# Third pair's queries and keys made during the first row maxima, its rotation handed to GpSimd and the DMA queue directly, and weight loads cut into pieces: a fused attention and mixture-of-experts layer on one Trainium2 core

## The chip, the cores and the metric

The kernel runs on one core of one Trainium2 chip. The metric is device time in microseconds (us), the median of several executions. Engine names are those of the profile: PE (TensorE), DVE (VectorE), ACT (ScalarE), POOL (GpSimd), SP (SyncE, which here does nothing but issue DMAs; "SPq" marks its queue).

## The reference: what is computed

Input x is 4 x 1024 tokens of 128 channels in bf16. There are 16 heads of 64 channels.

```python
q, k, v = x @ Wq.T + bq, x @ Wk.T + bk, x @ Wv.T + bv       # split into 16 heads
q, k = q * cos + rotate_half(q) * sin, k * cos + rotate_half(k) * sin
attn = softmax(q @ k.T / 8)                                 # 1024 x 1024 for each batch and head
x = layernorm(x + (attn @ v) @ Wo.T + bo)
shared = silu(x @ w1.T) * (x @ w2.T) @ w3.T                 # hidden 512
gates = sigmoid(x @ router.T) * mask_of_top_2(sigmoid(...) + expert_bias)
routed = sum over 8 experts of (silu(h1) * h2 * gate) @ w3[e]
out = layernorm(x + shared + routed)
```

## The kernel before

All engines' programs are written out by hand, each with its own instruction order, and joined by semaphores. There are 4 batches x 16 heads = 64 heads, counted by `g`. Two heads share a 128-channel block, a pair, counted by `n = g // 2` from 0 (so the "third pair" is n = 2, heads 4 and 5). After the 64 heads comes the feed-forward part, which the change does not touch but for two semaphore counts.

**One head.** For each of 8 blocks of 128 queries, PE computes a 128 x 1024 block of scores into a two-slot PSUM `ring` (`score_mm`, L472) and DVE takes the negated row maximum of it (`row_max`, L877). Eight such maxima are turned by a DMA transpose on SP's queue (`turn_maxima`, L369) and written as one more row of the augmented queries (`maxima`, L363). Then PE computes the scores again, transposed and with the maximum already subtracted, in 16 pieces of 128 x 512 (`score`, L602), ACT takes the exponential (L1159), and PE multiplies with the values (`product`, L500). The maxima run ahead of the exponentials: block `m = 8 * g + u + LEAD` (LEAD = 14) is computed by `next_scores(g, u)` amid head g, so 14 blocks, `for m in range(LEAD)`, stand before head 0. This stretch is called the opening below.

**One pair's queries and keys.** PE projects them (`qk_mm`, L480; `v_mm`, L486 for values) into one of three slots of `pE`, which the exponentials' inputs share, and ACT moves them out (L1111, L1106). `odd_products(g)` is the table of which projection stands after which of the 16 score pieces of head g. `entry`, `e_full` and `e_done` count the uses of the slots. POOL adds the bias (`bias`, L1211), multiplies with the cosine (`rotate_cos`, L1218) and, once SP has swapped the halves by DMA (`swap_biased`, L408, issuing L351), with the sine (`rotate_sin`, L1222), and adds the two (`rotate_add`, L1229). SP spreads the result into the augmented tensors (`spread_next`, L403, issuing L357 and L359). Each step waits for the consumer of the pair before: ACT may not write the queries of pair n over those of pair n - 1 in `qk_raw` until `rope_done` says that pair n - 1 is rotated.

Pairs 0 and 1 are special: their queries and keys are projected before the first maxima (`qk_pro`, L507), with 1024 columns and the bias added by ACT in one instruction. Pair 2 goes the ordinary way, but all its parts stand in head 0. SP's program is one queue in order: for each head it does `spread_next`, `turn_maxima`, `turn_over` (the transpose of the finished output of a pair, L394), `maxima`, `swap_biased`, and in heads 0 to 3 `load_later`, which loads what the feed-forward part needs (`raw_w`, `xtok`, `wo` and small tensors).

## Time and profile before

| what | value |
|---|---|
| median of 3 runs (870.3 to 873.02) | 870.95 us |
| the profiled execution, its own time | 872.65 us |
| its span, first to last instruction | 870.9 us |
| mean granted TensorE clock | 0.983 of full speed |
| opening, heads, feed-forward part | until 31, 31 to 661, from 661 us |
| busy share of the span: PE, DVE, ACT, POOL | 97%, 90%, 80%, 72% |
| DVE busy from 200 to 300 us | 98.56 of 100 us |

The profile gives for each instruction its start and duration and, in brackets, how long its engine stood idle before it and what ended that. Instructions that follow one another on an engine in the same form are merged ("x14"). A duration of PE is modelled, so PE's start times say more than its busy share. "PEclk" is the granted clock: 1.00 is 2.4 GHz, 0.50 is 1.2 GHz.

### The profile page before, as it was taken

To read this page: it belongs to the slowest core of one execution; us is meant where nothing else is said; L and a number is where in the kernel's file an instruction comes from. 1 tells how busy PE (TensorE), PEld (TensorE's weight loads), DVE (VectorE), ACT (ScalarE), POOL (GpSimd) and SP (SyncE) were. 2 spreads that over 40 slices of the span, in tenths; PEclk is the share of its full clock that TensorE was granted. 3 is DMA by queue.
4 is the path that set the end of the run, shared out by engine and by line. 5 is a ranking of instruction groups with operands and counts; after the bars stand their busy time and mean duration, and the time that the engine had idled before them with its cause. 6 is when DMAs were issued, how large, how long until landed. Compare 5 with 4: busy or idle time off the path is not lost.

```text
span 870.9 us, 20816 instructions
## 1 busy us (share of the span) xinstructions
PE 843.2 (97%) x8062; PEld 528.0 (61%) x8062; DVE 786.7 (90%) x1131; ACT 693.9 (80%) x1430; POOL 630.6 (72%) x399
## 2 busy tenths in 40 slices
PE   5979999999999999999999999999998999999997
PEld 1345555555555555555555555555565888888886
DVE  8969999999999999999999999999987767778876
ACT  3579999999999999999999999999997333333230
POOL 4578988888798888888889898887751555434454
PEclk7789999999999999999999999999999999999999
DMA  5153333333333333333333243333312323332233
GB/s 146 46 148 92 78 71 71 67 66 78 84 74 76 65 76 69 65 69 82 82 68 77 65 77 67 66 77 78 66 37 54 98 98 111 110 101 64 71 109 122
DMA packets 80100, 70.07 MB, mean 80 GB/s; under 512 B 53570, under 2 KB 58050, under 8 KB 79874
## 3 DMA queue, kind: packets, MB, share of 16 engines
q1 hardware_dynamic: 80002, 68.74, 32.4%
q8 instruction: 64, 1.05, 0.5%
q14 instruction: 34, 0.28, 0.1%
HBM read 22.99 MB, written 2.23 MB: 29 GB/s over the span
## 4 chain that ended last, share of the span: by engine, by line
POOL 44%; PE 26%; issue 18%; DVE 6%; DMA 3%; ACT 1%; SPq 1%; POOLq 0%; DVEq 0%; ACTq 0%
POOL qk_rope L1229 13%; POOL qk_cos L1218 13%; POOL qk_swap L1222 7%; POOL qk_raw L1211 7%; PE ring L764 5%; PE pE L764 5%; PE pO L798 4%; PE pE L798 4%; POOL stage L1205 3%; PE pE L602 2%; DVE nmax L877 2%; PE ring L472 2%; PE ring L573 1%; PE pO L500 1%; DMA nmax_t<-nmax 1%
## 5 line engine op out<-in xcount | busy, mean ns | idle before, releaser
L877 DVE TENSOR_REDUCE nmax<-ring 128x1 bf16<-128x1024 f32 x512 | 599.9, 1219 | 20.8 <-PE ring L472 13.4
L1159 ACT ACTIVATE prob<-pE 128x512 bf16<-128x512 f32 x1024 | 558.3, 710 | 11.3 <-PE pE L602 10.2
L602 PE MATMUL pE<-qk_aug 128*128 128x512 bf16 x1024 | 355.0, 382 | 7.4 <-ACT qk_raw L1111 3.4
L472 PE MATMUL ring<-qk_aug 128*128 128x512 bf16 x1024 | 312.1, 387 | 5.1 <-DVE qk_aug L868 2.4
L500 PEld LDWEIGHTS pO<-vt,prob 128*128 128x128 bf16 x4096 | 209.0, 98 | 121.4 <-ACT o_sum L1120 11.9
L500 PE MATMUL pO<-vt,prob 128*128 128x65 bf16 x4096 | 245.1, 194 | 0.4 <-ACT o_sum L1120 0.4
L1222 POOL TENSOR_TENSOR qk_swap<-qk_swap,sin 128x1024 bf16<-128x1024 bf16 x62 | 131.6, 2123 | 70.0 <-DMA qk_swap<-qk_raw 69.8
L602 PEld LDWEIGHTS pE<-qk_aug 128*128 128x128 bf16 x1024 | 99.2, 97 | 101.6 <-ACT prob L1159 44.4
L1218 POOL TENSOR_TENSOR qk_cos<-qk_raw,cos 128x1024 bf16<-128x1024 bf16 x62 | 131.7, 2124 | 9.0
L1229 POOL TENSOR_TENSOR qk_rope<-qk_cos,qk_swap 128x1024 bf16<-128x1024 bf16 x62 | 131.6, 2124 | 7.2 <-POOL qk_swap L1222 5.3
L472 PEld LDWEIGHTS ring<-qk_aug 128*128 128x128 bf16 x1024 | 87.1, 98 | 55.0 <-DVE nmax L877 14.0
L1111 ACT ACTIVATE qk_raw<-pE 128x512 bf16<-128x512 f32 x120 | 85.3, 711 | 4.4 <-POOL qk_rope L1229 3.5
L1205 POOL TENSOR_TENSOR stage<-o_sum,recip 128x512 bf16<-128x512 f32 x64 | 66.8, 1043 | 15.7 <-DVE recip L887 15.7
L1150 ACT ACTIVATE prob<-ring 128x512 f32<-128x512 f32 x48 | 28.6, 597 | 58.7 <-PE ring L764 58.7
L1211 POOL TENSOR_SCALAR qk_raw<-qk_raw,bqk 128x1024 bf16<-128x1024 bf16 x60 | 67.3, 1122 | 4.4 <-ACT qk_raw L1111 4.4
L1150 ACT ACTIVATE prob<-pE 128x512 f32<-128x512 f32 x48 | 28.7, 597 | 51.3 <-PE pE L764 51.3
L1306 POOL TENSOR_TENSOR qk_aug<-qk_aug,arena 128x512 f32<-128x512 f32 x16 | 20.0, 1288 | 40.2 <-DMA arena<-gates 40.2
L1120 ACT ACTIVATE o_sum<-pO 128x260 f32<-128x260 f32 x95 | 47.4, 499 | 0.1
L480 PE MATMUL pE<-xT,wqkv 128*128 128x512 bf16 x120 | 46.6, 388 | 0.0
L764 PE MATMUL pE<-x1T,w_hi 128*128 128x512 f32 x96 | 42.2, 439 | 2.6 <-ACT prob L1150 1.3
L764 PE MATMUL ring<-x1T,w_hi 128*128 128x512 f32 x96 | 42.6, 443 | 0.6 <-DVE raw_w L986 0.6
L1106 ACT ACTIVATE vt<-pE 128x512 bf16<-128x512 f32 x62 | 42.9, 692 | 0.0
(171 smaller groups left out, 792.9 us busy)
## 6 DMA issues: line engine op xcount, KB each, us to landing
arena<-gates SPq DMA_DIRECT2D x64, 256.0 KB, 5.3
qk_aug<-qk_rope SPq DMA_DIRECT2D x126, 128.0 KB, 2.3
qk_swap<-qk_raw SPq DMA_DIRECT2D x124, 128.0 KB, 2.3
out_dram<-sum SPq DMA_DIRECT2D x7, 256.0 KB, 2.3
raw_w<-in_w_upT SPq DMA_DIRECT2D x4, 384.0 KB, 3.4
qk_aug<-nmax_t SPq DMA_DIRECT2D x64, 2.0 KB
xtok<-in_xtok SPq DMA_DIRECT2D x1, 1024.0 KB
nmax_t<-nmax SPq DMA_TRANSPOSE x63, 2.3
```

The source lines that it names most:

```text
L472: mm = pe.matmul(ring[:, r, half * 512:half * 512 + 512], q_aug[:, par, h, q * P:q * P + P], k_aug[:, par, h, half * 512:half * 512 + 512] ...
L500: mm = pe.matmul(o_view[:, q, :], prob[:, kt, q * P:q * P + P], vt[:, par, kt, h, :], start=(kt == 0 and q == 0), stop=(kt == KT - 1), ski ...
L602: pe.matmul(pE[:, at % SLOTS, :], k_aug[:, g // 2 % 2, g % 2, s % 8 * P:s % 8 * P + P], q_aug[:, g // 2 % 2, g % 2, s // 8 * HALF:s // 8 * ...
L764: mm = pe.matmul(H[c % 2][k], (w_hi, w_lo)[part][:, b, :], x1T[:, G % 2, :], start=(part == 0), stop=(part == 1))
L877: dve.tensor_reduce(nmax[:, hp, q:q + 1], ring[:, r, :], AX.X, ALU.max, negate=True).then_inc(max_done, 1)
L1111: act.activation(qk_raw[:, k, half * 512:half * 512 + 512], pE[:, slot, :], ACT.Copy).then_inc(e_done, 1)
L1159: act.activation(prob[:, s % PBUF, :], pE[:, at % SLOTS, :], ACT.Exp, scale=SCALE).then_inc(e_done, 1)
L1205: pool.tensor_tensor(to, o_sum[:, hp, :, 0:DH], recip[:, hp, :].unsqueeze(2).to_broadcast([P, KT, DH]), ALU.mult).then_inc(scaled, 1)
L1211: pool.tensor_scalar(qk_raw[:, k, :], qk_raw[:, k, :], bqk[:, k, n % PAIRS:n % PAIRS + 1], 1.0, ALU.add, ALU.mult).then_inc(biased[k], 1)
L1218: pool.tensor_tensor(qk_cos[:, k, :], qk_raw[:, k, :], cos[:], ALU.mult).then_inc(cos_done[k], 1)
L1222: pool.tensor_tensor(qk_swap[:, k, :], qk_swap[:, k, :], sin[:], ALU.mult).then_inc(sin_done[k], 1)
L1229: pool.tensor_tensor(qk_rope[:, k, :], qk_cos[:, k, :], qk_swap[:, k, :], ALU.add).then_inc(rope_done[k], 1)
```

## The change

Six projections leave the table of heads 0 and 1 (four 512-column parts of pair 2's queries and keys in head 0, pair 1's two halves of values in heads 0 and 1). They are made in the opening instead, between its score blocks, each as one unit of 1024 columns with one ACT instruction of 1024 columns behind it; for queries and keys that instruction adds the bias. The number of slot uses before head 0, `PRO_ENTRIES`, goes from 6 to 9. The turning of head 0's maxima on PE stands one block earlier. POOL no longer adds a bias for pair 2 and takes both cosines of it straight behind pair 1's rotation; it no longer fills the row of ones of the odd head, which ACT does before its first other work. SP issues pair 2's swaps around pair 1's spread, before head 0's loop, and no longer in it. `load_later` moves from heads 0 to 3 to heads 4 to 19, with eight pieces of `raw_w` instead of four, and four of `xtok` instead of one.

```diff
-PRO_ENTRIES = 6
+PRO_ENTRIES = 9
+KEYS_AT, QUERIES_AT = (None, 4, 7), (None, 5, 8)
...
     if g == 0:
-        found.update({0: [("q", 0, 2)], 2: [("q", 1, 2)], 4: [("k", 0, 2)], 6: [("k", 1, 2)], 10: [("v", 0, 1)]})
-    elif g % 2 == 0:
+        return found
+    if g % 2 == 0:
...
-        if n + 1 < NB * PAIRS:
+        if n and n + 1 < NB * PAIRS:
             found[12] = [("v", 1, n + 1)]
...
             def load_later(t):
-                part = slice(t * NBLK // 2, (t + 1) * NBLK // 2)
-                sp.dma_start(raw_w[:, part, :], a["w_upT"][:, part, :]).then_inc(ld_w, 16)
-                for to, name in ([(xtok, "xtok")], [(wo, "woT"), (bo, "bo"), (bvT, "bvT")], [(raw_rw, "rwT"), (ebias, "ebias")],
-                                 [(order, "order")])[t]:
-                    sp.dma_start(to[:], a[name]).then_inc(ld_b, 16)
+                if t < 8:
+                    part = slice(t * NBLK // 4, (t + 1) * NBLK // 4)
+                    sp.dma_start(raw_w[:, part, :], a["w_upT"][:, part, :]).then_inc(ld_w, 16)
+                elif t < 12:
+                    part = slice((t - 8) * NT // 4, (t - 7) * NT // 4)
+                    sp.dma_start(xtok[:, part, :], a["xtok"][:, part, :]).then_inc(ld_b, 16)
+                else:
+                    for to, name in ([(wo, "woT")], [(bo, "bo"), (bvT, "bvT")], [(raw_rw, "rwT"), (ebias, "ebias")],
+                                     [(order, "order")])[t - 12]:
+                        sp.dma_start(to[:], a[name]).then_inc(ld_b, 16)
...
+            sp.wait_ge(rope_done[1], 1)
+            sp.wait_ge(e_done, KEYS_AT[2])
+            swap(1)
             spread_next(1, 0, 0)
+            sp.wait_ge(e_done, QUERIES_AT[2])
+            swap(0)
...
-                if g == 0:
-                    swap_biased(2, 0)
-                if g % 2 == 0 and n + 2 < NB * PAIRS:
+                if g and g % 2 == 0 and n + 2 < NB * PAIRS:
                     swap_biased(n + 2, 1)
...
-                if g < 4:
-                    load_later(g)
+                if 4 <= g < 20:
+                    load_later(g - 4)
...
             for m in range(LEAD):
-                if m == KT + 2:
+                if m == 2:
+                    pe.wait_ge(e_done, QUERIES_AT[1])
+                    for half in range(2):
+                        mm = v_half(pE[:, half, :], half, 0, 1)
+                    mm.then_inc(e_full, 1)
+                if m == 4:
+                    pe.wait_ge(e_done, KEYS_AT[2] - 1)
+                    qk_pro(wk[:, 2 * P:3 * P], (pE[:, 0, :], pE[:, 1, :])).then_inc(e_full, 1)
+                if m == 6:
+                    pe.wait_ge(e_done, QUERIES_AT[2] - 1)
+                    qk_pro(wq[:, 2 * P:3 * P], (pE[:, 0, :], pE[:, 1, :])).then_inc(e_full, 1)
+                if m == KT + 1:
...
+            act.wait_ge(consts, 2)
+            for par in range(2):
+                act.wait_ge(memz[par], 1)
+            act.activation(k_aug[MROW[1]:MROW[1] + 1, :, 1, :], ones[:, 0:1].unsqueeze(2).to_broadcast([1, 2, S]),
+                           ACT.Copy).then_inc(aug_zero, 1)
...
+            act.wait_ge(e_full, QUERIES_AT[1] + 1)
+            act.activation(vt[:, 1, :, :, 0:DH], pE[:, 0:2, :].rearrange("p a (k h c) -> p (a k) h c", k=4, h=2),
+                           ACT.Copy).then_inc(e_done, 1)
+            for k in (1, 0):
+                act.wait_ge(cos_done[k], 1)
+                act.wait_ge(swap_in[k], 32)
+                act.wait_ge(e_full, (QUERIES_AT, KEYS_AT)[k][2])
+                act.activation(qk_raw[:, k, :].rearrange("p (a s) -> p a s", a=2), pE[:, 0:2, :], ACT.Identity,
+                               bias=bqk[:, k, 2:3]).then_inc(e_done, 1)
...
-            pool.memset(k_aug[MROW[1]:MROW[1] + 1, :, 1, :], 1.0).then_inc(aug_zero, 1)
...
                 if g == 0:
-                    bias(n, 0)
-                    rotate_cos(n, 0)
-                if g % 2 == 0:
+                    for k in (0, 1):
+                        rotate_cos(2, k)
+                    for k in (1, 0):
+                        rotate_sin(2, k)
+                        rotate_add(2, k)
+                elif g % 2 == 0:
```

PE's program in the opening, from the second pair of score matmuls (m = 1, the row that waits for `e_done`) to the fifth (m = 4), before:

```order
L472 MATMUL ring<-qk_aug 128x512 [waits e_done]
L472 MATMUL ring<-qk_aug 128x512
L472 MATMUL ring<-qk_aug 128x512 [waits max_done]
L472 MATMUL ring<-qk_aug 128x512
L472 MATMUL ring<-qk_aug 128x512 [waits max_done]
L472 MATMUL ring<-qk_aug 128x512
L472 MATMUL ring<-qk_aug 128x512 [waits max_done]
L472 MATMUL ring<-qk_aug 128x512
```

and the same place of the changed kernel, whose line numbers are 12 higher:

```order
L484 MATMUL ring<-qk_aug 128x512 [waits e_done]
L484 MATMUL ring<-qk_aug 128x512
L498 MATMUL pE<-wqkv,xT 128x128 [waits e_done]
L498 MATMUL pE<-wqkv,xT 128x128 x7
L484 MATMUL ring<-qk_aug 128x512 [waits max_done]
L484 MATMUL ring<-qk_aug 128x512
L484 MATMUL ring<-qk_aug 128x512 [waits max_done]
L484 MATMUL ring<-qk_aug 128x512
L519 MATMUL pE<-xT,wqkv 128x512 [waits e_done]
L519 MATMUL pE<-xT,wqkv 128x512
L484 MATMUL ring<-qk_aug 128x512 [waits max_done]
L484 MATMUL ring<-qk_aug 128x512
```

Pair 1's values now stand between m = 1 and m = 2, pair 2's keys between m = 3 and m = 4; its queries stand in the same way before m = 6.

SP's queue from the write of head 0's maxima (`qk_aug<-nmax_t`) into head 1, before:

```order
L363 DMA qk_aug<-nmax_t 1x8x128 [waits e_done]
...
L369 DMA_TRANSPOSE nmax_t<-nmax 128x128 [waits mrow_in,max_done]
L363 DMA qk_aug<-nmax_t 1x8x128 [waits max_turned]
L351 DMA qk_swap<-qk_raw 64x1024 [waits q_biased,rope_q_done]
L351 DMA qk_swap<-qk_raw 64x1024
L351 DMA qk_swap<-qk_raw 64x1024 [waits k_biased,rope_k_done]
L351 DMA qk_swap<-qk_raw 64x1024
L386 DMA raw_w<-in_w_upT 128x768
L389 DMA xtok<-in_xtok 128x4096
L369 DMA_TRANSPOSE nmax_t<-nmax 128x128 [waits mrow_in,max_done]
L363 DMA qk_aug<-nmax_t 1x8x128 [waits max_turned]
```

(The "..." stands for pair 1's two spreads.) The same stretch in the changed kernel, where the line numbers are 3 higher:

```order
L366 DMA qk_aug<-nmax_t 1x8x128 [waits e_done]
L354 DMA qk_swap<-qk_raw 64x1024 [waits e_done,rope_k_done]
L354 DMA qk_swap<-qk_raw 64x1024
...
L354 DMA qk_swap<-qk_raw 64x1024 [waits e_done]
L354 DMA qk_swap<-qk_raw 64x1024
...
L372 DMA_TRANSPOSE nmax_t<-nmax 128x128 [waits mrow_in,max_done]
L366 DMA qk_aug<-nmax_t 1x8x128 [waits max_turned]
L372 DMA_TRANSPOSE nmax_t<-nmax 128x128 [waits mrow_in,max_done]
L366 DMA qk_aug<-nmax_t 1x8x128 [waits max_turned]
```

(The two "..." stand for pair 1's first and second spread.) Nothing stands any more between the write of head 1's maxima and the transpose of head 2's; the swaps have moved ahead of both.

ACT's program in head 0 (L1159 is the exponential), before:

```order
L1104 ACTIVATE nmax_t<-pE 8x128 [waits e_full]
L1159 ACTIVATE prob<-pE 128x512 [waits e_full]
L1111 ACTIVATE qk_raw<-pE 128x512 [waits e_full,rope_q_done]
L1159 ACTIVATE prob<-pE 128x512 [waits e_full] x2
L1111 ACTIVATE qk_raw<-pE 128x512 [waits e_full]
L1159 ACTIVATE prob<-pE 128x512 [waits e_full] x2
```

and after, from the last instruction of the opening that was there before:

```order
L1160 ACTIVATE qk_raw<-pE,bqk 128x1024 [waits e_full]
L1163 ACTIVATE vt<-pE 128x16x64 [waits e_full]
L1170 ACTIVATE qk_raw<-pE,bqk 128x1024 [waits e_full,swap_k_in,cos_k_done]
L1170 ACTIVATE qk_raw<-pE,bqk 128x1024 [waits e_full,swap_q_in,cos_q_done]
L1120 ACTIVATE nmax_t<-pE 8x128 [waits e_full]
L1189 ACTIVATE prob<-pE 128x512 [waits e_full] x11
```

The moves out of PSUM for pair 2 now stand before head 0's maxima, as three long instructions, and head 0's exponentials follow one another.

## Rows read from the trace of the kernel before

**Rows 1.** Busy time by stretch: opening, and middle of the heads.
```profile
14.50:29.60 15.10, 13.17 (x28) 1.89 (x27) 15.10 (x14) 0.27 (x1) 14.28 (x7) 0.50 0.38 104
...
200.00:300.00 100.00, 100.00 (x1054) 55.74 (x1053) 98.56 (x99) 100.00 (x212) 86.31 (x51) 1.00 0.34 74
```

**Rows 2.** Timeline of DVE, the same block of two successive pairs: start, duration, instruction.
```profile
314.70 7.04 DVE L877 TENSOR_REDUCE nmax<-ring 128x1 bf16<-128x1024 f32 x6
...
334.15 2.36 DVE L877 TENSOR_REDUCE nmax<-ring 128x1 bf16<-128x1024 f32 x2
```

**Rows 3.** Timeline of DVE, 14 to 91 us: each idle time of it.
```profile
14.57 16.48 DVE L877 TENSOR_REDUCE nmax<-ring 128x1 bf16<-128x1024 f32 x14
31.96 1.23 DVE L877 TENSOR_REDUCE nmax<-ring 128x1 bf16<-128x1024 f32 x1 [0.91 <-PE ring L472]
33.46 1.23 DVE L877 TENSOR_REDUCE nmax<-ring 128x1 bf16<-128x1024 f32 x1 [0.27 <-PE ring L472]
35.00 6.98 DVE L877 TENSOR_REDUCE nmax<-ring 128x1 bf16<-128x1024 f32 x6 [0.31 <-PE ring L472]
42.31 1.23 DVE L877 TENSOR_REDUCE nmax<-ring 128x1 bf16<-128x1024 f32 x1 [0.33 <-PE ring L472]
...
48.95 1.23 DVE L877 TENSOR_REDUCE nmax<-ring 128x1 bf16<-128x1024 f32 x1 [3.90 <-PE ring L472]
51.74 1.23 DVE L877 TENSOR_REDUCE nmax<-ring 128x1 bf16<-128x1024 f32 x1 [1.57 <-PE ring L472]
53.49 4.90 DVE L877 TENSOR_REDUCE nmax<-ring 128x1 bf16<-128x1024 f32 x4 [0.52 <-PE ring L472]
...
59.88 6.89 DVE L877 TENSOR_REDUCE nmax<-ring 128x1 bf16<-128x1024 f32 x6 [1.38 <-PE ring L472]
...
69.61 1.23 DVE L877 TENSOR_REDUCE nmax<-ring 128x1 bf16<-128x1024 f32 x1 [0.52 <-PE ring L472]
...
90.20 1.23 DVE L877 TENSOR_REDUCE nmax<-ring 128x1 bf16<-128x1024 f32 x1 [1.35 <-PE ring L472]
```

**Rows 4.** Timeline of PE: three scores, in heads 1, 5 and 13.
```profile
47.45 0.61 PE L602 MATMUL pE<-qk_aug 128*128 128x512 bf16 x1 [3.45 <-ACT qk_raw L1111]
...
89.34 0.39 PE L602 MATMUL pE<-qk_aug 128*128 128x512 bf16 x1 [1.19 <-DMA qk_aug<-nmax_t]
...
167.46 0.38 PE L602 MATMUL pE<-qk_aug 128*128 128x512 bf16 x1
```

**Rows 5.** Timeline of POOL until 47 us.
```profile
14.77 1.79 POOL L1239 MEMSET qk_aug<- 1x2048 bf16 x1 [8.01 <-issue]
...
24.95 4.19 POOL L1229 TENSOR_TENSOR qk_rope<-qk_cos,qk_swap 128x1024 bf16<-128x1024 bf16 x2
...
44.65 2.12 POOL L1229 TENSOR_TENSOR qk_rope<-qk_cos,qk_swap 128x1024 bf16<-128x1024 bf16 x1 [0.17 <-POOL qk_swap L1222]
```

**Rows 6.** Timeline of SP's DMA issues: start, duration, instruction.
```profile
39.34 9.69 SPq L351 DMA_DIRECT2D qk_swap<-qk_raw  x4
...
50.27 1.19 SPq L369 DMA_TRANSPOSE nmax_t<-nmax  x1
...
80.96 0.35 SPq L386 DMA_DIRECT2D raw_w<-in_w_upT  x1
...
164.01 0.69 SPq L363 DMA_DIRECT2D qk_aug<-nmax_t  x1
```

**Rows 7.** Timeline of PE in the opening.
```profile
8.67 0.63 PE L486 MATMUL pE<-wqkv,xT 128*128 128x128 bf16 x8 [0.44 <-ACT qk_swap L1129]
...
18.21 2.17 PE L472 MATMUL ring<-qk_aug 128*128 128x512 bf16 x4 [0.19 <-DVE nmax L877]
```

**Rows 8.** Timeline of ACT in the opening: its last 1024-column move.
```profile
11.26 1.12 ACT L1140 ACTIVATE qk_raw<-pE,bqk 128x1024 bf16<-128x1024 f32 x1
```

**Rows 9.** The page, part 6: KB each, median us from issue to landing.
```profile
qk_aug<-qk_rope SPq DMA_DIRECT2D x126, 128.0 KB, 2.3
```

**Rows 10.** The first reader of `raw_w`: count, duration ns, first and last start.
```profile
L1277 POOL CAST w_hi<-raw_w x1: 2744/2744/2744, 634.9 to 634.9; 128x3072 fp32r<-128x3072 f32 x1
```

More of the change, by code:

```diff
@@ L374, in _ @@
                 sp.wait_ge(aug0, 2 * k + 2)
-                sp.wait_ge(e_done, PRO_ENTRIES - 1 - k)
+                sp.wait_ge(e_done, (QUERIES_AT, KEYS_AT)[k][1])
                 swap(k)
@@ L535, in _ @@
                 if m == 1:
-                    pe.wait_ge(e_done, PRO_ENTRIES - 2)
+                    pe.wait_ge(e_done, KEYS_AT[1])
                 elif m == 0:
@@ L542, in _ @@
                 if m == 0:
-                    pe.wait_ge(aug_zero, 1)
+                    pe.wait_ge(aug_zero, 2)
                     pe.wait_ge(aug0, 4)
                 if m == KT:
-                    pe.wait_ge(aug_zero, 2)
                     pe.wait_ge(aug_in[1], 32)
@@ L552, in fixed_row @@
             def fixed_row():
-                pe.wait_ge(ld_b, 112)
+                pe.wait_ge(ld_b, 160)
                 pe.wait_ge(bvb_done, 1)
@@ L640, in even_head @@
                 score(g, 0)
-                if g == 0:
-                    projections(g, 0)
                 product(g - 1, 1, 5)
@@ L646, in even_head @@
                 score(g, 2)
-                if g == 0:
-                    projections(g, 2)
                 product(g - 1, 1, 6, 7)
@@ L652, in even_head @@
                 score(g, 4)
-                if g == 0:
-                    projections(g, 4)
                 score(g, 5)
@@ L676, in even_head @@
                 score(g, 10)
-                if g == 0:
-                    projections(g, 10)
                 if g == NB * NH - 2:
@@ L889, in split_router @@
             def split_router():
-                dve.wait_ge(ld_b, 112)
+                dve.wait_ge(ld_b, 160)
                 dve.tensor_copy(rw[:, 0, :], raw_rw[:]).then_inc(r_split, 1)
@@ L1131, in _ @@
             act.wait_ge(e_full, 3)
-            act.wait_ge(consts, 2)
             act.activation(vt[:, 0, :, :, 0:DH], pE[:, 0:2, :].rearrange("p a (k h c) -> p (a k) h c", k=4, h=2),
@@ L1216, in rotate_cos @@
                     pool.wait_ge(rope_done[k], n - 1)
-                    pool.wait_ge(biased[k], n - 1)
+                if n == 2:
+                    pool.wait_ge(e_done, (QUERIES_AT, KEYS_AT)[k][2])
+                elif n > 2:
+                    pool.wait_ge(biased[k], n - 2)
                 pool.tensor_tensor(qk_cos[:, k, :], qk_raw[:, k, :], cos[:], ALU.mult).then_inc(cos_done[k], 1)
@@ L1244, in _ @@
             for k in (1, 0):
-                pool.wait_ge(e_done, PRO_ENTRIES - 1 - k)
+                pool.wait_ge(e_done, (QUERIES_AT, KEYS_AT)[k][1])
                 rotate_cos(1, k)
@@ L1271, in _ @@
                     rotate_cos(n + 1, 0)
-            pool.wait_ge(ld_b, 112)
+            pool.wait_ge(ld_b, 160)
             pool.tensor_copy(bvb[:], bvT[:].unsqueeze(2).to_broadcast([P, PAIRS, P])).then_inc(bvb_done, 1)
@@ L1275, in _ @@
             scale(NB * NH - 5, 1)
-            pool.wait_ge(ld_w, 64)
+            pool.wait_ge(ld_w, 128)
             pool.tensor_copy(w_hi[:], raw_w[:]).then_inc(w_split, 1)
```

4 lines of the change are left out of this document (1 added, 3 removed).

## The prediction

> **What bounds the kernel now.** I read the page first. PE is busy 97% of the span and DVE 90%, but the share of PE is modelled and says little, so the table by stretch comes next: in the middle of the heads DVE works 98.56 of 100 us at full PE clock [rows 1]. The timeline of DVE tells the same: one block's maximum starts at 314.70 and the same block of the next pair at 334.15 [rows 2], so a pair costs 19.45 us, and DVE's 16 maxima with their few copies fill it. DVE sets the end there, and nothing that other engines save is worth anything. What can be won is where DVE waits. Its idle times are listed in [rows 3]. The opening has none: 14 maxima in 16.48 us, 1.177 each. From there to 91 us they are 0.91, 0.27, 0.31, 0.33, 3.90, 1.57, 0.52, 1.38, 0.52 and 1.35, together 11.06 us. As a check: from the maximum at 31.96 to the same block of the next pair at 59.88 are 27.92 us, 8.47 above a pair's 19.45, and the gaps in between sum to 8.28.
>
> Three causes stand behind them. (1) Head 0's start: PE at half clock has projections among the scores. (2) Head 1: PE stands still for 3.45 us until ACT has moved out the first half of the fourth pair's queries [rows 4], and ACT was itself held until POOL had rotated the third pair's queries, at 44.65 + 2.12 = 46.77 [rows 5]. The clock fell to half meanwhile (the next score lasts 0.61 us and not 0.38 [rows 4]), which gives the 1.57 and 0.52 behind the 3.90. (3) Head 2: SP's queue stood in the swap of the third pair's keys, four issues stretched over 9.69 us from 39.34, so the transpose of head 2's maxima went out at 50.27 [rows 6], with a 1 MB load right ahead of it; the 1.38 follows. The 0.52 and 1.35 come at heads 3 and 5, where again a head's maxima arrive late behind loads (PE waits 1.19 for them at 89.34 [rows 4]).
>
> **The opening gets work: +1.1 us.** A block is two matmuls of 512 columns; at the opening's 1.2 GHz (granted 0.50 [rows 1]) they take 0.85 us. Two blocks last from 18.21 to 20.38 [rows 7], DVE reaches the second of them, its sixth maximum, at 14.57 + 5 x 1.177 = 20.45. So PE idles 1.177 - 0.85 = 0.32 us a block, and has 0.1 spare beyond it. The values cost PE 0.63 (the row at 8.67 is pair 0's [rows 7]), so DVE is 0.63 - 0.42 = 0.2 late; keys and queries 0.85 each, 0.43 late each. Sum 1.1. From below it is 0 (all in PE's idle time, or the clock rises as PE gets denser), from above the whole 2.3 of inserted matmuls. ACT has been idle since 12.38 [rows 8] and moves each out in 1.12, before the next insertion two blocks (2.35 us) later wants the slots. The earlier turn of head 0's maxima I put at nothing: one 128-column matmul under the 0.32 of idle time. ACT's new row of ones is 2048 columns on one partition. No row shows it; from two of its 1024-column moves [rows 8] it would be 2.2 us, from POOL's fill of that same row 1.8 [rows 5]. It lies in the time in which ACT waits for the first projection. If it were not covered, ACT's early moves would slip by some tenths, which DVE's additions ahead of the first maximum would feel only in part: 0 to 0.4, taken as 0.
>
> **Head 0 loses its projections: -0.9.** Its first three gaps are 1.49. Afterwards two scores (0.85 at half clock) still stand ahead of each block, so the first is 0.85 - 0.42 = 0.43 late and the second, on the edge of full clock, by half of that: 0.6 is left.
>
> **The POOL wait goes: -7.3.** POOL starts 1.85 us earlier (the 1.79 fill and its wait are gone), so pair 1's rotation ends at 29.14 - 1.85 = 27.3 [rows 5]. Then two cosines (4.19, the price of two of any of these [rows 5]) to 31.5, the keys' sine to 33.6, the sum. The sum waits until pair 1's two spreads have landed: SP has 8 issues after 27.3, at about 0.6 each (0.35 to 0.69 for single ones [rows 6]) until 32.2, and the last lands some 2 us later (2.3 [rows 9]), 34.2. Keys are done at 36.3, queries at 40.6. ACT needs that at head 1's second score. PE, which lives on the slots that ACT empties, came to a stand at 47.45 - 3.45 = 44.0 [rows 4], so ACT's need lay a few scores ahead of it, at 42 to 43. So 1 us or more is spare, and POOL's bias for pair 2 is gone besides. With no wait in SP's queue, the transpose of head 2's maxima goes when they are ready, some 4 us ahead of need. Of the gaps 3.90, 1.57, 0.52 and 1.38, together 7.37, the 0.1 that even a quiet pair shows at this place stays. What is late next: head 1's own maxima, behind SP's 8 issues. They end at 32.2, and the maxima are not complete until some 35, so I add 0.2 and no more.
>
> **The loads move: -1.6 and +1.0.** Heads 3 and 5 lose loads from their queue: 0.52 and 1.35 less what stays (0.3) is 1.6. Heads 4 to 19 get them. The trouble spot is the odd head: SP does spread, transpose, output transpose and maxima in one row, and the piece is issued ahead of all that. In a quiet pair the write of head 13's maxima is issued at 164.01 [rows 6], lands at 166.3 if it takes the 2.3 of a spread [rows 9], and the score starts at 167.46 [rows 4]: 1.2 us spare. An issue costs 0.6 or less (0.35 in [rows 6]), and half a `raw_w` load perhaps 0.5 on the rings. That is hidden, except when something else is late too. Six odd heads get a heavy piece; I price a third of them at 0.5, 1.0 in all. From above it is 0.7 each, 4.2; from below 0. Even heads have more room and cost nothing.
>
> A rule of the Trainium skill speaks against cutting the loads: "DMA: Bandwidth & Descriptors", section "Bandwidth", wants DMAs of 1 MiB or more, and its section "Anatomy of one DMA" gives each a fixed 2.0 us. By that the 7 additional DMAs would be 14 us of transfer. The trace has no reader who would feel it, as `raw_w` is first read at 634.9 [rows 10]; the sum stands without this sentence.
>
> **Sum.** 1.1 - 0.9 - 7.3 + 0.2 - 1.6 + 1.0 = -7.5 us against the profiled 872.65, 865.15. That execution was 1.70 above the median of 870.95, so the median would be 863.45; I say 863.4. Nothing later than head 20 moves, and a pair stays at 19.45.
>
> **The rivals.**
> - *The pieces cost more.* With 4.2 for them and 2.3 for the opening the gain shrinks to 3.1: 867.9. For it: head 5 was 1.19 late behind one `raw_w` load. Against: that load was twice the size, with a second DMA behind it.
> - *The wait comes back at head 1.* POOL's sum hangs on spreads, SP's queue and the order keys before queries, while ACT wants the queries. If their end is not 40.6 but 45, PE waits some 3 us again and the clock falls again with it: gain 3.5 to 4, 867.3. For it: my chain for POOL has only 1 to 2 us of room. Against: all its steps have measured durations.
> - *The change doesn't do what it says.* The steady heads might have run on slack gathered anywhere, so that the time won is lost in heads 3 to 20: 870 to 871. Against it: DVE's 19.45 has no slack to give back.
> - *Slower.* Every piece, at even heads too, holds back that head's maxima as at head 5. 16 x 1.19 = 19.0 more, against 8.5 won elsewhere (1.1 - 0.9 - 7.3 + 0.2 - 1.6), gives 881.5. It decides from 0.53 us a piece. Against: the even head's maxima are issued after the wait for DVE, by when the piece is out. The skill's rule above would add to this one, if the transfers and not the issues delayed the maxima.
>
> **How the numbers follow.** The forecast (gain 5 to 10) has 0.73, dear pieces 0.10, the wait at head 1 0.07, no effect 0.04, slower 0.06. The forecast's own range is 861 to 866: from all 11.06 gone at no price (859.9, held unlikely) to prices near their upper ends. To leave out no more than 2 in 10 I reach to 867.6 above and 860.8 below. 0.3% is 2.6 us, about what a measurement of this kernel can tell. Faster by more than that: the forecast and nearly all of the next two, 0.87. Same: 0.07, no effect and the far end of dear pieces. Slower: 0.06.
>
> **What the new profile would show.** DVE's 14 opening maxima over 17 to 18 us, with gaps of 0.2 to 0.5 behind the three insertions. Three ACT moves of about 1.1 us between 16 and 24 us. Head 0 to head 2 with no PE gap above 1 us and the clock at full from 34 us on. The distance between the same block of pairs 1 and 2 (formerly 27.92) below 21. POOL's rotation of the third pair done near 41. Pair after pair 19.45 to 19.9 in heads 4 to 19. Wrong would be: a wait of ACT for `qk_rope` in head 1; a PE wait for maxima at each odd head from 7 to 17; or an opening above 18.8 us.

## The result, and the profile after

| | kernel before | changed kernel |
|---|---|---|
| median of 6 runs each | 870.73 us (870.1 to 873.02) | 863.48 us (862.06 to 865.37) |
| profiled execution, own time / span | 872.65 / 870.9 us | 863.33 / 861.5 us |
| mean granted TensorE clock in it | 0.983 | 0.994 |

The ratio is 0.9914, 95% interval 0.9897 to 0.9930: 870.95 x 0.0086 = 7.5 us less, between 6.1 and 9.0. Forecast were 863.4 us and a gain of 7.5 us.

The profiled executions lie 9.32 us apart, more than the medians. The profile of before had a slower opening than most of its executions; the part on the spare matmuls shows that.

DVE's timeline of the changed kernel, from the first maximum to 99 us: start, duration, instruction, in brackets the idle time before it. The answer to [rows 3].

```profile
14.73 4.71 DVE L893 TENSOR_REDUCE nmax<-ring 128x1 bf16<-128x1024 f32 x4
19.91 21.72 DVE L893 TENSOR_REDUCE nmax<-ring 128x1 bf16<-128x1024 f32 x19 [0.48 <-PE ring L484]
...
50.04 6.96 DVE L893 TENSOR_REDUCE nmax<-ring 128x1 bf16<-128x1024 f32 x6
...
69.41 7.05 DVE L893 TENSOR_REDUCE nmax<-ring 128x1 bf16<-128x1024 f32 x6
...
88.87 7.05 DVE L893 TENSOR_REDUCE nmax<-ring 128x1 bf16<-128x1024 f32 x6
...
98.64 1.23 DVE L893 TENSOR_REDUCE nmax<-ring 128x1 bf16<-128x1024 f32 x1 [0.39 <-PE ring L484]
```

Of the ten gaps before 91 us, together 11.06 us, none is left. One of 0.48 is new: it stands behind the keys, inserted before the fifth block. The block that began at 59.88 begins at 50.04, and from it a pair takes 19.37 and 19.46 us.

The table by stretch of the changed kernel (us from:to, length, busy PE, PEld, DVE, ACT, POOL, granted clock, DMA share, GB/s). Its first row answers to that of [rows 1].

```profile
14.50:29.60 15.10, 10.82 (x39) 3.03 (x38) 14.62 (x14) 3.52 (x4) 14.58 (x8) 0.77 0.51 135
29.60:47.50 17.90, 17.46 (x167) 9.29 (x166) 17.90 (x17) 16.12 (x33) 12.60 (x8) 1.00 0.19 42
```

POOL's and ACT's timelines of the same run, at the place where [rows 5] has POOL's end of the third pair's queries at 46.77:

```profile
27.52 4.20 POOL L1251 TENSOR_TENSOR qk_cos<-qk_raw,cos 128x1024 bf16<-128x1024 bf16 x2
31.67 2.12 POOL L1255 TENSOR_TENSOR qk_swap<-qk_swap,sin 128x1024 bf16<-128x1024 bf16 x1
33.96 2.12 POOL L1262 TENSOR_TENSOR qk_rope<-qk_cos,qk_swap 128x1024 bf16<-128x1024 bf16 x1 [0.17 <-DMA qk_aug<-qk_aug]
36.04 2.12 POOL L1255 TENSOR_TENSOR qk_swap<-qk_swap,sin 128x1024 bf16<-128x1024 bf16 x1
38.33 2.12 POOL L1262 TENSOR_TENSOR qk_rope<-qk_cos,qk_swap 128x1024 bf16<-128x1024 bf16 x1 [0.17 <-POOL qk_swap L1255]
```
```profile
3.44 1.91 ACT L1144 ACTIVATE qk_aug<-ones 1x2048 bf16<-1x2048 bf16 x1 [1.23 <-DVE nmax L864]
5.92 1.11 ACT L1148 ACTIVATE qk_swap<-ring,b_f 128x1024 bf16<-128x1024 f32 x1 [0.58 <-DVE b_f L869]
...
41.11 0.62 ACT L1127 ACTIVATE qk_raw<-pE 128x512 bf16<-128x512 f32 x1
```

POOL ends the queries at 40.45, ACT takes the next ones at 41.11 and waits for nothing. The row of ones costs ACT 1.91 us, in its idle time: behind it ACT still stands idle for 0.58 us before the first projection's move. So the estimate of 2.2 was high, and the row did stay covered.

### The profile page after: what moved, and what is told of

Read it like the earlier page. It is cut to its first block, busy times and chain, and to the rows that moved or that the text cites. A ratio compares the mean times of both kernels' runs of the same rounds, so it can differ in the third digit from the quotient of the medians.

```text
span 861.5 us, 20817 instructions
## 1 busy us (share of the span) xinstructions
PE 836.5 (97%) x8062; PEld 527.9 (61%) x8062; DVE 785.6 (91%) x1131; ACT 695.7 (81%) x1428; POOL 626.3 (73%) x396
## 4 chain that ended last, share of the span: by engine, by line
PE 42%; POOL 33%; issue 13%; DVE 6%; DMA 3%; ACT 2%; SPq 1%; POOLq 0%; DVEq 0%; ACTq 0%
POOL qk_rope L1262 10%; POOL qk_cos L1251 10%; PE pE L626 8%; PE ring L484 7%; POOL qk_swap L1255 6%; POOL qk_raw L1241 5%; PE ring L780 5%; PE pE L780 5%; PE pO L512 4%; PE pO L814 4%; PE pE L814 4%; POOL stage L1235 3%; DVE nmax L893 2%; DMA qk_aug<-qk_aug 2%; ACT prob L1189 2%
## 5 line engine op out<-in xcount | busy, mean ns | idle before, releaser
L484 PE MATMUL ring<-qk_aug 128*128 128x512 bf16 x1024 | 306.2, 381 | 7.5 <-DVE nmax L893 3.8
L1251 POOL TENSOR_TENSOR qk_cos<-qk_raw,cos 128x1024 bf16<-128x1024 bf16 x62 | 131.5, 2123 | 16.7 <-DVE qk_rope L888 8.0
L1127 ACT ACTIVATE qk_raw<-pE 128x512 bf16<-128x512 f32 x116 | 82.6, 712 | 0.0
L1241 POOL TENSOR_SCALAR qk_raw<-qk_raw,bqk 128x1024 bf16<-128x1024 bf16 x58 | 64.9, 1118 | 4.8 <-ACT qk_raw L1127 4.8
L492 PE MATMUL pE<-xT,wqkv 128*128 128x512 bf16 x116 | 44.3, 382 | 0.0
```

The lines of the kernel that those rows point to most:

```text
L484: mm = pe.matmul(ring[:, r, half * 512:half * 512 + 512], q_aug[:, par, h, q * P:q * P + P], k_aug[:, par, h, half * 512:half * 512 + 512] ...
L1127: act.activation(qk_raw[:, k, half * 512:half * 512 + 512], pE[:, slot, :], ACT.Copy).then_inc(e_done, 1)
L1241: pool.tensor_scalar(qk_raw[:, k, :], qk_raw[:, k, :], bqk[:, k, n % PAIRS:n % PAIRS + 1], 1.0, ALU.add, ALU.mult).then_inc(biased[k], 1)
L1251: pool.tensor_tensor(qk_cos[:, k, :], qk_raw[:, k, :], cos[:], ALU.mult).then_inc(cos_done[k], 1)
```

## The experiments

Each ran beside the kernel before on the same chip. Medians are comparable only between kernels that ran together, so the ratio to the kernel before is used for all other comparisons. The changed kernel's is 0.9914 (the first ratio below), and 0.9895 (0.9877 to 0.9913; the second) when it was run again beside the last three edits. What happened in heads 0 to 5 is read from profiles, one for each kernel. "The block of 50.04" and the like name a maximum by its start in the changed kernel's profile.

**The loads back where they were.** The changed kernel with `load_later` of the kernel before (four `raw_w` loads and one of `xtok`) at its old place.

```diff
-                if 4 <= g < 20:
-                    load_later(g - 4)
+                if g < 4:
+                    load_later(g)
```

> The changed kernel with the weight loads put back as they were (heads 0 to 3, four raw_w loads, xtok whole); everything else stays changed. Theory A (the swaps' place on SP's queue and POOL's start carry the gain; the loads only cost heads 2, 3 and 5): head 2's maxima come a little late behind the 1 MB load, heads 3 and 5 wait 0.4 and 1.2 us as before, so 2 to 3 us slower than the changed kernel, 865.5 to 866.5 us. Rival L (the loads beside the maxima were the main trouble): the 1 MB load alone brings back a wait of 3 us or more at head 2, 868 us or above.

Measured: 864.04 us (863.04 to 866.64), ratio 0.9909 (0.9890 to 0.9928). No loss against 0.9914. The waits of DVE from 31 to 100 us in its profile (who waits for whom: total us, times, longest):

```profile
DVE nmax L888 <- PE ring L479: 1.6, 2, 1.3
```

The 1.3 is head 5, the 1.35 of [rows 3] again. Head 2 has nothing to wait for, although 1 MB goes out at 37.71 us, as SP's issues show:

```profile
37.71 0.42 SPq L392 DMA_DIRECT2D xtok<-in_xtok  x1
42.81 1.12 SPq L372 DMA_TRANSPOSE nmax_t<-nmax  x1
45.04 0.69 SPq L366 DMA_DIRECT2D qk_aug<-nmax_t  x1
```

The transpose of its maxima leaves at 42.81, not at 50.27 as in [rows 6] (43.12 in the changed kernel), and what waits for its landing goes out at 45.04. So rival L fell. Theory A had the place right at head 5 and the sum wrong: it expected 2 to 3 us, and the wait cost nothing that the medians show.

**The loads alone moved.** The kernel before with the changed `load_later` (sixteen steps) at its new place.

```diff
-                if g < 4:
-                    load_later(g)
+                if 4 <= g < 20:
+                    load_later(g - 4)
```

> The kernel before with the loads alone moved (heads 4 to 19, in pieces). Theory A: the wait of 3.45 us in head 1 and the half clock behind it stay; head 2's maxima turn in 2.3 us instead of 6.6, so of the gap of 1.38 about 1.1 goes, and 1.6 at heads 3 and 5; the pieces cost 0.5 to 1.0: 868.5 us (2.0 to 2.5 below the kernel before). Rival L: most of the gain is here, 866 us or less.

Measured: 872.37 us (870.48 to 874.88), ratio 1.0003 (0.9991 to 1.0015). The expected 2 to 2.5 us are not there. DVE's timeline of it, head 1:

```profile
47.95 1.23 DVE L882 TENSOR_REDUCE nmax<-ring 128x1 bf16<-128x1024 f32 x1 [4.08 <-PE ring L477]
50.75 1.23 DVE L882 TENSOR_REDUCE nmax<-ring 128x1 bf16<-128x1024 f32 x1 [1.57 <-PE ring L477]
```

The wait of head 1 is untouched, while the gaps of 1.38, 0.52 and 1.35 of [rows 3] are gone, 3.25 us together. As much came back later. Waits of DVE from 91 to 650 us, first this kernel, then the kernel before:

```profile
DVE nmax L882 <- PE ring L477: 6.5, 10, 1.4
```
```profile
DVE nmax L877 <- PE ring L472: 3.7, 6, 1.4
```

The 3.7 still counts the 1.35 of [rows 3], since the maximum behind it (90.20) runs across 91 us. Without it the kernel before has 2.35 us in five gaps, so 4.2 more stand here. The changed kernel has 3.5 there in its first profile and 5.4 in its second, so a difference of 2 us of such gaps arises between two executions of one program, and what part of the 4.2 is the loads' doing is open. By this kernel's median the loads' move is worth 0.3 us on the side of a loss, give or take 1.0 (871 x 0.0012). The experiment before this one agrees, less sharply.

**The third pair's swaps behind head 1's maxima.** In the changed kernel:

```diff
-            sp.wait_ge(rope_done[1], 1)
-            sp.wait_ge(e_done, KEYS_AT[2])
-            swap(1)
             spread_next(1, 0, 0)
-            sp.wait_ge(e_done, QUERIES_AT[2])
-            swap(0)
...
+                if g == 0:
+                    sp.wait_ge(rope_done[1], 1)
+                    sp.wait_ge(e_done, KEYS_AT[2])
+                    swap(1)
+                    sp.wait_ge(e_done, QUERIES_AT[2])
+                    swap(0)
```

> The changed kernel with the third pair's two swaps issued behind head 1's maxima, where they stood before, and all else changed. Theory A: the swaps go out near 37 us and land from 39.3 on, POOL's rotation of that pair ends near 47 instead of 40.5, ACT and PE wait 5 to 6 us in head 1 and the PE clock falls with them: 6 to 7 us slower than the changed kernel, 869.5 to 870.5 us. Rival P (what counts is that the projections left head 0 and POOL has no bias to add; where SP issues the swaps is of no weight): within 1 us of the changed kernel, 863 to 864.5 us.

Measured: 875.54 us (872.52 to 876.66), ratio 1.0037 (1.0025 to 1.0050), slower than the kernel before. POOL's timeline and PE's waits from 28 to 110 us:

```profile
39.09 2.13 POOL L1256 TENSOR_TENSOR qk_swap<-qk_swap,sin 128x1024 bf16<-128x1024 bf16 x1 [7.55 <-DMA qk_swap<-qk_raw]
...
45.73 2.11 POOL L1263 TENSOR_TENSOR qk_rope<-qk_cos,qk_swap 128x1024 bf16<-128x1024 bf16 x1 [0.17 <-POOL qk_swap L1256]
```
```profile
PE pE L627 <- ACT qk_raw L1128: 7.3, 1, 7.3
```

POOL sits 7.55 us for the swapped halves and ends the queries at 47.84; ACT holds PE for 7.3. In the changed kernel ACT wants the queries at 41, not at 43 as before, since head 1 itself starts earlier. The projections are out of head 0 here too, POOL has no bias to add and starts just as early, and all the gain is gone and 3 us more. The edit costs 1.0037 - 0.9914 = 0.0123, or 10.7 of 871 us (12.4 by the second ratio). Rival P fell. Theory A had the mechanism and undersized it by some 4 us: it took 5 to 6 us of wait for 7.3, and in DVE's gaps that wait (7.71) and the 1.57 and 0.48 of half clock behind it are 9.8.

Not all of this is the swaps' place. The changed kernel rotates the keys first, and the kernel before took the queries first. With late swaps that order matters: the keys' sine and addition, from 39.09 to 43.45, stand ahead of the queries'. Queries first would have ended near 43.5 (an estimate from these rows: 47.84 less the keys' 4.36), and ACT, idle from 40.47, would have waited some 3 us and not 7.4. No run has late swaps with queries first, so the 10.7 us are the price of both together.

**Spare matmuls in the opening.** The kernel before with the same three groups of matmuls before blocks 2, 4 and 6, their results unread.

```diff
             for m in range(LEAD):
+                if m == 2:
+                    pe.wait_ge(e_done, PRO_ENTRIES - 1)
+                    for half in range(2):
+                        v_half(pE[:, half, :], half, 0, 1)
+                if m == 4:
+                    qk_pro(wk[:, 2 * P:3 * P], (pE[:, 0, :], pE[:, 1, :]))
+                if m == 6:
+                    qk_pro(wq[:, 2 * P:3 * P], (pE[:, 0, :], pE[:, 1, :]))
```

> The kernel before with the same three groups of projection matmuls put into the opening whose results nobody reads (ACT moves nothing out, head 0's own projections stay): only PE's density in the opening changes. Theory C (denser matmuls raise PE's clock inside the opening, which pays for them): granted clock clearly above 0.50 between 14.5 and 29.6 us, maxima 1.13 instead of 1.18 us apart after it rises, the 17th maximum at or before 35.0 us (it would be 34.0 to 34.5), total 0.5 to 1.0 below the kernel before. Rival D (the terms of the prediction: each group delays DVE, clock stays at half): the 17th maximum 1.1 us later, near 36.1, total 1 us above the kernel before.

Measured: 872.63 us (870.64 to 873.51), ratio 0.9999 (0.9988 to 1.0010). The opening's stretch:

```profile
14.50:29.60 15.10, 10.16 (x40) 3.03 (x39) 15.10 (x15) 0.41 (x2) 14.29 (x7) 0.89 0.39 104
```

DVE has no gap there (15.10 of 15.10), and the 17th maximum begins at 33.54 instead of 35.00. So in the profile the insertion cost nothing, as theory C has it, and rival D (the prediction's own term) fell. But theory C's total gain is not seen either, though the clock did rise: over their whole span the eleven executions of this kernel had a granted clock of 0.990 to 0.998, the 29 of the kernel before beside them 0.986 to 0.994. The load experiment above shows why little was to be won. It has the opening of the kernel before instruction for instruction, and yet its 17th maximum is at 33.82. Its mean clock from 14.5 to 29.6 us was 0.79 and not the 0.50 of [rows 1]. The moment at which the clock rises differs from execution to execution, and the profile of before was an unlucky one, by about 1.2 us (35.00 - 33.82). Its clock over the span, 0.983, says the same: of the 47 executions of the kernel before that ran beside the experiments, three were at 0.983 or below.

**Forty more pieces.** Behind each of heads 20 to 59, one `raw_w` piece of 192 KB is loaded once more.

```diff
+                if 20 <= g < 60:
+                    sp.wait_ge(ld_w, (8 + g - 20) * 16)
+                    part = slice(g % 8 * NBLK // 4, (g % 8 + 1) * NBLK // 4)
+                    sp.dma_start(raw_w[:, part, :], a["w_upT"][:, part, :]).then_inc(ld_w, 16)
```

> The changed kernel with 40 more loads of one raw_w piece each (the same data again), one behind each of heads 20 to 59. Prices a piece. Theory S (the prediction's price: every third piece at an odd head finds something else late and costs 0.5 us): 20 odd heads give +3.3, 866.8 us. Theory N (what the two load experiments suggest: a piece of 192 KB is hidden in SP's spare time): within 0.8 us of the changed kernel. Theory U (the rival 'slower'): 0.5 us or more for each piece, +20 us.

Measured: 867.22 us (865.11 to 869.38), ratio 0.9933 (0.9915 to 0.9950). That is 1.7 us above the changed kernel's 0.9914 and 3.3 above its 0.9895, the first with overlapping intervals, the second with intervals 0.0002 apart; divided by forty that is 0.04 to 0.08 us a piece. Theory U (0.5 a piece) fell. S (3.3 us in all) and N (under 0.8) cannot be told apart. Its profile has something else: in head 1, which is the changed kernel's to the instruction, POOL's addition waited.

```profile
35.48 2.12 POOL L1266 TENSOR_TENSOR qk_rope<-qk_cos,qk_swap 128x1024 bf16<-128x1024 bf16 x1 [1.61 <-DMA qk_aug<-qk_aug]
```

The spread's last issue began only 0.08 us later than in the changed kernel's profile (31.96 and 31.88), but it landed 1.4 us later (POOL waited 0.17 there), and ACT and PE then stood 1.4 and 1.3 us. The chain of POOL has so little room that a late landing shows. This wait has nothing to do with the forty pieces, so the price of a piece may be lower still.

**The row of ones on POOL again.** The changed kernel with the `memset` of the kernel before on POOL, and PE's wait for it at block 8.

```diff
-            act.activation(k_aug[MROW[1]:MROW[1] + 1, :, 1, :], ones[:, 0:1].unsqueeze(2).to_broadcast([1, 2, S]),
-                           ACT.Copy).then_inc(aug_zero, 1)
...
             pool.wait_ge(rope0_whole, 2)
+            pool.wait_ge(memz[0], 1)
+            pool.memset(k_aug[MROW[1]:MROW[1] + 1, :, 1, :], 1.0).then_inc(aug_zero, 1)
+            pool.wait_ge(aug_zero, 2)
```

> The changed kernel with the row of ones filled by POOL again, ahead of pair 1's cosines, and not by ACT. POOL's chain shifts by 1.8 us. In the changed kernel's trace POOL ends the third pair's queries at 40.45 us and ACT moves the next queries at 41.11, 0.66 us apart. Theory A: that spare is used up, ACT waits 1.1 to 1.2 us and PE about 1 us in head 1 (L626 behind ACT qk_raw), 0.8 to 1.5 us slower. Rival: the spare is larger than the rows show (ACT can fall behind by one exponential without PE feeling it), PE waits nothing, same time.

Measured: 867.58 us (866.71 to 869.91), ratio 0.9943 (0.9925 to 0.9961), 2.5 us above the changed kernel by the first ratio, whose interval it overlaps, and 4.2 by the second, which it does not. ACT's and PE's timelines of it:

```profile
43.09 0.60 ACT L1128 ACTIVATE qk_raw<-pE 128x512 bf16<-128x512 f32 x1 [2.14 <-POOL qk_rope L1259]
```
```profile
43.74 0.39 PE L627 MATMUL pE<-qk_aug 128*128 128x512 bf16 x1 [1.99 <-ACT qk_raw L1128]
```

Theory A holds and was small again: 1.8 us more on the chain, and a spread that landed later (POOL waited 1.04 for it), became 2.0 us at PE. The later landing is in part chance: SP's last issue of that spread took 1.46 us here and 0.60 in the changed kernel. Still, the ones' row, a side matter of the change, carries a part of the gain.

**The second pair's values in heads 0 and 1 again.** They leave the opening and go back into the table, with one slot use fewer.

```diff
     if g == 0:
-        return found
+        return {10: [("v", 0, 1)]}
...
-        if n and n + 1 < NB * PAIRS:
+        if n + 1 < NB * PAIRS:
             found[12] = [("v", 1, n + 1)]
...
-                if m == 2:
-                    pe.wait_ge(e_done, QUERIES_AT[1])
-                    for half in range(2):
-                        mm = v_half(pE[:, half, :], half, 0, 1)
-                    mm.then_inc(e_full, 1)
```

> The changed kernel with the second pair's values projected in heads 0 and 1 again (two halves), queries and keys of the third pair still in the opening. Theory A (DVE sets the pace in heads 0 and 1, PE and ACT have room for two more projections): within 0.5 us of the changed kernel, no PE gap over 0.3 us. Rival W (what counts is work taken off PE and ACT in heads 0 and 1): a third of the gain gone, +2 us.

Measured: 865.42 us (863.51 to 867.32), ratio 0.9910 (0.9892 to 0.9927). Theory A holds: no difference, no waiting of ACT for POOL, and the block of 50.04 begins at 50.23, behind one new gap of DVE of 0.34 in head 0. Taking the values off PE and ACT in heads 0 and 1 is worth nothing measurable. Whether the same is true of the queries and keys was not tried: the early swaps need them.

**Output transpose behind the maxima.** SP's loop in the changed kernel:

```diff
-                if g % 2 == 0 and n > 1:
-                    turn_over(n - 2)
                 if g + 1 < NB * NH:
                     sp.wait_ge(max_turned, g * 16 + 16)
                     maxima((g + 1) // 2 % 2, (g + 1) % 2)
+                if g % 2 == 0 and n > 1:
+                    turn_over(n - 2)
```

> The changed kernel with SP issuing a head's maxima before the transpose of a finished pair's output (turn_over) and not behind it; nothing else moves. DVE's gaps from 91 us on sum to 3.6 us in the changed kernel, most of them at odd heads, where the output's transpose (1.3 us of issue, 256 KB) stands ahead of the maxima. Theory T (those gaps are the maxima queued behind that transpose): the maxima land 0.3 to 1.5 us earlier at odd heads, the gaps sum to 1 us or less, 1.5 to 3 us faster than the changed kernel. Rival: the gaps come from elsewhere and stay, same time.

Measured: 863.61 us (862.10 to 863.84), ratio 0.9889 (0.9873 to 0.9904), 2.2 us below the changed kernel's first ratio but within the interval of its second. The waits of DVE from 91 to 650 us:

```profile
DVE nmax L893 <- PE ring L484: 3.7, 7, 1.2
```

They were to fall to 1 and stayed at 3.7. Whether the edit gains anything is open, and theory T's reason would not be it.

**Queries before keys.** In the changed kernel, SP's swaps of pair 2, and POOL's additions of pair 1 and rotation of pair 2:

```diff
-            sp.wait_ge(rope_done[1], 1)
-            sp.wait_ge(e_done, KEYS_AT[2])
-            swap(1)
-            spread_next(1, 0, 0)
+            sp.wait_ge(rope_done[0], 1)
             sp.wait_ge(e_done, QUERIES_AT[2])
             swap(0)
+            spread_next(1, 0, 0)
+            sp.wait_ge(e_done, KEYS_AT[2])
+            swap(1)
...
-                    for k in (1, 0):
+                    for k in (0, 1):
                         rotate_sin(2, k)
                         rotate_add(2, k)
```

> The changed kernel with queries before keys in POOL's additions for pair 1, in POOL's sine and addition for pair 2, and in SP's swaps for pair 2. ACT needs the queries first (head 1), the keys only in head 2. Theory Q (POOL's chain for the queries has so little room that it holds ACT in those executions in which the opening runs fast, as in the profile with forty more pieces, where ACT waited 1.4 us for it): the third pair's queries are rotated near 36 us, 4 us earlier, the wait is never there, 0.3 to 1.0 us faster than the changed kernel run beside it. Rival: the changed kernel's own profile shows no such wait, so same time within 0.3 us.

Measured: 864.24 us (863.89 to 864.83), ratio 0.9900 (0.9886 to 0.9915), against 863.55 us and 0.9895 of the changed kernel beside it. Theory Q's gain is not there, as far as four executions of each can tell. The edit did make room: POOL waited 1.86 us for the spread, yet ended the queries at 37.76 and not near 36, and ACT took the next ones at 40.35, 2.6 us later.

**Both together.** The last two edits in one kernel.

> Queries first and the finished pair's output turned behind the maxima, together, on the changed kernel. If both gains are real and separate they add: 2 to 3 us faster than the changed kernel beside it. If the DVE gaps from slow DMA issues only move elsewhere: within 1 us of it.

Measured: 862.57 us (862.18 to 863.26), ratio 0.9880 (0.9863 to 0.9898): 1.0 us below the changed kernel beside it, and the intervals overlap. The 2 to 3 us of two separate gains are not there.

**Both, and matmuls ahead of the opening.** Their results are unread.

```diff
+            for _ in range(4):
+                pe.matmul(pE[:, 2, :], wk[:, P:2 * P], xT[:, 0:512], start=True, stop=True)
             for m in range(LEAD):
```

> As the one before, with four more matmuls of 512 columns, whose result nobody reads, in PE's idle time of 2.5 us ahead of the first maximum. Theory C (the clock's rise in the opening is what differs from run to run, and PE kept busy ahead of it makes it early): granted clock above 0.9 between 14.5 and 29.6 us, no DVE gap in the opening, 0.3 to 0.8 us faster than without them. Rival: they delay the first maximum or do nothing, same or 0.3 us slower.

Measured: 861.44 us (860.74 to 862.17), ratio 0.9868 (0.9852 to 0.9883). Its opening:

```profile
14.50:29.60 15.10, 9.32 (x41) 2.47 (x39) 15.10 (x15) 3.67 (x5) 14.34 (x7) 1.00 0.50 130
```

Full clock throughout, no gap in DVE. But the two kernels with forty more pieces and with the row of ones on POOL show 1.00 here too, without these matmuls, so one profile doesn't credit them with it. The version is 2.1 us below the changed kernel beside it, no execution of the one reaching the other's, and the fastest version of the study. Its step over the version before it, 1.1 us, is more than the one gap of 0.47 that that one's opening had; whether these matmuls or chance made it was not settled.

**The changed kernel again.**

> The changed kernel, unaltered, as the measure for the other three on the same chip and for the spread between executions: 0.9914 of the kernel before, within 0.2%. Its profile may show the clock of the opening rise at another moment than 21.9 us; if it rises early, ACT should be seen waiting up to 1.4 us for the third pair's queries in head 1 (theory Q).

Measured: 863.55 us (862.90 to 865.41), ratio 0.9895 (0.9877 to 0.9913). The opening's mean clock was 0.92 and not 0.77, and DVE has no gap in it where the first profile has 0.48. ACT and POOL in head 1:

```profile
40.60 0.62 ACT L1127 ACTIVATE qk_raw<-pE 128x512 bf16<-128x512 f32 x1
```
```profile
38.34 2.12 POOL L1262 TENSOR_TENSOR qk_rope<-qk_cos,qk_swap 128x1024 bf16<-128x1024 bf16 x1 [0.17 <-POOL qk_swap L1255]
```

POOL ends at 40.46, ACT starts at 40.60. Nobody waits, with 0.14 us to spare. So theory Q had nothing to win here, and 1.8 us more on the chain had to cost at once.

## Why the prediction was right

The time and the size were right, and so was the main mechanism: the POOL wait carries -7.3 of the -7.5. That the other terms (+1.1, -0.9, +0.2, -1.6, +1.0, together -0.2) came to nothing together is partly luck, as +1.1 and -1.6 were each wrong. DVE's last maxima, in the profile of before and of the changed kernel (the last begins 1.14 us behind the start of its row):

```profile
645.61 2.36 DVE L877 TENSOR_REDUCE nmax<-ring 128x1 bf16<-128x1024 f32 x2
```
```profile
635.06 2.36 DVE L893 TENSOR_REDUCE nmax<-ring 128x1 bf16<-128x1024 f32 x2
```

Set beside the sum, with the places at which DVE's maxima begin (in brackets, before and after):

| stretch | forecast | profiles | by experiment |
|---|---|---|---|
| to the 17th maximum (35.00 to 33.53) | +1.1 - 0.9 = +0.2 | -1.5 | 0.0, give or take 1.0, for the matmuls (the +1.1) |
| to the 31st (59.88 to 50.04), less that | -7.3 + 0.2 = -7.1 | -8.4 | -10.7 hangs on early swaps, given keys first |
| to the same block two pairs later (100.06 to 88.87), less that | -1.6 | -1.4 | +0.3, give or take 1.0, for all of the loads' move |
| to the last (646.75 to 636.20), less that | +1.0 | +0.6 | 0.04 to 0.08 a piece |
| behind the last maximum | 0 | +1.2 | not the change: the clock, see below |
| sum | -7.5 | -9.3 (before rounding) | -7.5 (ratio) |

**The POOL wait goes: -7.3.** Right in kind and nearly in size. The forecast had POOL's queries end at 40.6; it was 40.45. It had 1 us or more to spare, which was 0.66 and 0.14 in two executions, since ACT's need came at 41.1 and 40.6, not 42 to 43. PE had stood still at 44.0, but the instruction that held it up was ACT's, which had come to its wait at 46.80 - 3.52 = 43.28, and head 1 now begins almost 2 us earlier.

The stretch gave 8.4 where 7.1 were forecast. The gap of 0.33 before the maximum of 42.31 [rows 3] stood in no term of the forecast, though it too is gone (with the values back in head 0 it is there again, 0.34), and the 0.2 added for head 1's maxima did not show. About 0.7 of the excess is a rate: without its gaps the stretch took 24.88 - 7.70 = 17.2 us before and 16.5 after. A row of 19 maxima lasts 18 steps and one duration: (21.72 - 1.23) / 18 = 1.138 us a step at 19.91, against (7.05 - 1.23) / 5 = 1.164 in the rows of 69.41 and 88.87.

**The opening gets work: +1.1 us.** Mis-sized, in the direction of its lower bound. Of the eleven profiles whose opening carries all three insertions, seven show no gap of DVE, two 0.16 and two 0.47 and 0.48. Where PE was still at half clock an insertion could cost what was priced: 0.48 and 0.47 us behind the keys (forecast 0.43), 0.16 behind the values (0.2). It need not: in the two profiles with 0.16, the keys also came at half clock (1.06 us for their two matmuls) and cost nothing. The fourteen maxima of the changed kernel take 19.91 + 9 x 1.138 + 1.23 - 14.73 = 16.7 us, not 17 to 18. The lower bound named the reason, a clock that rises as PE gets denser: with spare matmuls as the only difference the clock over the span was 0.990 to 0.998 against 0.986 to 0.994. The term that failed is this +1.1, by taking half clock for granted throughout. The mean clock of this stretch was anything from 0.77 to 1.00 with the insertions, and 0.50 and 0.79 without them.

**Head 0 loses its projections: -0.9.** No experiment has this alone. The term took 1.49 us of gaps from a profile with an unlucky opening: the load experiment, with the same projections in head 0, has one gap of 0.36 in their place. So on the median there was less to win than 0.9.

**The loads move: -1.6 and +1.0.** The net was small, as forecast, but the -1.6 failed: a gap that goes at heads 3 and 5 did not shorten the kernel by as much. The kernel before with the loads moved lost three gaps and its median did not move. That was my rival "no effect" for this one edit. The +1.0 for the pieces stays possible: 0.5 us at every third odd head would be 3.3 us for the forty more, and 1.7 to 3.3 were measured.

**The rivals.** *The wait comes back at head 1* is what the changed kernel just escapes; the late swaps and the row of ones on POOL each bring it back. *Slower* fell with the forty pieces. *The pieces cost more* fell with them: 1.7 to 3.3 us over twenty odd heads is 0.08 to 0.17 at each, not the 0.7 of its price. What the Trainium skill says for large DMAs ("DMA: Bandwidth & Descriptors", section "Bandwidth") set no time here. It asks for 1 MiB or more, but the uncut loads gave 0.9909, the cut ones 0.9914, and nobody waits for `raw_w`. The fixed 2.0 us that the prediction took from the Trainium skill ("DMA: Bandwidth & Descriptors", section "Anatomy of one DMA") is given there for DMAs that GpSimd issues. Here SP issues them, and no run prices it.

**The 1.2 us behind the last maximum.** They are lost in one place of the feed-forward part, whose instructions the change leaves alone. DVE, in the profile of before and of the changed kernel, at the same instruction:

```profile
676.45 0.69 DVE L986 TENSOR_TENSOR qk_raw<-prob,ring 128x512 f32<-128x512 f32 x1 [0.78 <-ACT prob L1150]
```
```profile
667.09 0.69 DVE L1002 TENSOR_TENSOR qk_raw<-prob,ring 128x512 f32<-128x512 f32 x1 [1.89 <-ACT prob L1180]
```

and the rows by stretch around it, again before and after (the third value from the end is the granted clock):

```profile
673.50:677.00 3.50, 3.49 (x18) 2.25 (x18) 2.28 (x6) 1.48 (x4) 0.00 (x0) 1.00 0.01 2
```
```profile
663.50:667.00 3.50, 3.50 (x13) 2.10 (x13) 1.25 (x2) 1.21 (x3) 0.00 (x0) 0.52 0.00 0
```

The changed kernel's execution fell to half clock here, the other did not. Six more of the fourteen profiles fell too (0.57 to 0.68 over 4 us at this place). From the start of the last row of maxima to the end, these seven take 226.0 to 227.0 us and the seven at full clock 225.1 to 225.7. One of the seven slower ones is the kernel before with spare matmuls, and one is the changed kernel run again, so it is no part of the change; five of the changed kernel's variants are among the quicker ones.

**Left open.** What the later gaps of DVE come from (2.1 to 7.1 us from 91 us on in the fourteen profiles), and why as much as the loads' move removed came back there. They fall on like places in the profiles, with sizes that differ between executions of one program. Also open is what made the last versions faster; both had full clock at the place above and the changed kernel beside them had not, which is 0.5 and 0.9 us of their profiles' lead.

## What to carry to other kernels

Before crediting an edit with the idle time it removes, find which of its parts sets the time at which the next consumer's data is ready: here two swaps issued late in one DMA queue, with the keys rotated first, cost 10.7 us, and the values put back on PE and ACT nothing measurable. When a wait has just been removed, measure the room left at that place; 0.14 us means that the next small edit on the same chain costs in full. Compare two profiles of one program before reading a difference of 2 us between two programs: here a clock that rose or fell at another moment made 1.2 us twice, once in the opening and once behind the heads.

## What the runs showed of the hardware that was not expected

The granted clock from 14.5 to 29.6 us differed in programs whose instructions up to there are the same: 0.50 and 0.79 for the opening of the kernel before, 0.77, 0.84, 0.92 and 1.00 for that of the changed one. At half clock DVE's maxima stood further apart, though no wait is on record: the fourteen of [rows 3], all at 0.50, stand (16.48 - 1.23) / 13 = 1.173 us apart, the nineteen of the changed kernel, nearly all at full clock, 1.138. ACT filled a row of 2048 elements in 1.91 us, POOL's fill in [rows 5] took 1.79.
